# Final exps split around gelu 0 to 2, GpSimd's long operations in halves, the late attention's output added by VectorE in place, and kept masks moved

### What is the reference?

```python
# three layers
scores = leaky(si[:, :, None] + sj[:, None, :] + attn_b[l])      # slope 0.2
attn = softmax(where(mask, scores, -inf), axis=-1)
h = layernorm(x + attn @ x, g1[l], beta1[l])
ff = gelu(h @ W1[l] + b1[l]) @ W2[l] + b2[l]
x = layernorm(h + ff, g2[l], beta2[l])
...
# the whole: x = x + layers(relu(layernorm(x)), adj)
h = relu(layernorm(x))
Wh = h @ W
e = where(adj > 0, leaky(s_i[:, :, None] + s_j[:, None, :]), -9e15)
attention = softmax(e, axis=1)
return x + leaky(attention @ Wh)
```

### Which lines change?

ScalarE runs only the first two of the four final exps at the end of slots 0 and 2, and the other two in the next slot, behind gelu 2 and the first half of the second norm's application. VectorE scales `wh` in two halves, with 1 - 0.2 in the factor. The late output no longer goes through `o_tmp`: where ScalarE scaled, VectorE took a maximum and GpSimd added, VectorE now adds 0.25 times the product to `x_res` and then max(product, 0). GpSimd's operations over 1024 elements are cut into two over 512, and `residual_shift` stands further back. GpSimd waits for the attention's norm before its last `gelu_lo`. The two small scalings by `s_j` stand ahead of the wait for the transposes. `scores_row` stands ahead of `up(4)` in slots that are not late and whose scores are there. Copying the kept masks (ScalarE) is moved behind gelu 5, in slots 2 and 4, and `final_mask` (VectorE) is moved too.

```diff
@@ -276,7 +275,7 @@
                 if not first and k == 3:
                     self.late = (pair * 2 - 1, 1)
 
-                self.keep = {2: (pair * 2, 0), 5 if not last else 4: (pair * 2 + 1, 1)}.get(k)
+                self.keep = {2: (pair * 2, 0), 4: (pair * 2 + 1, 1)}.get(k)
                 self.early_masks = (pair * 2 + 2, 0) if k == 3 and not last else None
                 self.prepare = pair * 2 + 2 + side if layer == LAST and not last else None
                 self.turn = pair * (STEPS - 2) + k - 1
@@ -331,7 +330,7 @@
 
             def store(g, side):
                 for c in range(NC):
-                    sp.wait_ge(o_ready.sem, o_ready.at(g, c + 1))
+                    sp.wait_ge(o_leaky.sem, o_leaky.at(g, c + 1))
                     sp.dma_start(out[g][c * P:(c + 1) * P, :], x_res[:, side, c, :]).then_inc(stored[side].sem, 16)
 
             load_adjacency(0, (0, 1))
@@ -505,12 +504,16 @@
             def final_rows(g, banks):
                 columns_to_rows(banks[1], wh[:, :, D]).then_inc(g_rows.sem, 1)
 
-            def final_out(g, banks, chunks):
-                pe.wait_ge(wh_scaled.sem, wh_scaled.at(g))
+            def final_out(g, banks, chunks, step=None):
                 for c in chunks:
+                    if c < 2 and step is not None:
+
+                        pe.wait_ge(ln2_apply.sem, ln2_apply.at(step, c + 1))
                     if c >= 2:
                         pe.wait_ge(o_leaky.sem, o_leaky.at(g, c - 1))
                     for j in range(NC):
+                        if c == 0 and j % 2 == 0:
+                            pe.wait_ge(wh_scaled.sem, wh_scaled.at(g, j // 2 + 1))
                         last = pe.matmul(banks[c % 2][:, 0:D], probs[:, j, c * P:(c + 1) * P], wh[:, j, 0:D],
                                          start=(j == 0), stop=(j == NC - 1))
                     last.then_inc(o_done.sem, 1)
@@ -540,6 +543,8 @@
                 up(n, layer, 3)
                 down(n, side, layer, 0, s.late[0] if s.late is not None else None, s.masks_in)
                 down(n, side, layer, 1)
+                if s.attend and s.late is None and (s.layer_a > 0 or s.begins):
+                    scores_row(n + 1)
                 up(n, layer, 4)
 
             def slot(s, pair):
@@ -549,12 +554,9 @@
                 graph_a = s.first_x if s.begins else s.ff_graph + 2 if s.ff_graph is not None else None
                 start_of(s, pair)
                 if s.late is not None:
-
-                    pe.wait_ge(ln2_apply.sem, ln2_apply.at(n - 1))
-                    final_out(s.late[0], free, (0, 1))
-                if not soon:
+                    final_out(s.late[0], free, (0, 1), n - 1)
+                if s.late is not None:
                     scores_row(n + 1)
-                if s.late is not None:
                     final_out(s.late[0], free, (2, 3))
                 early_turn = s.final is not None and not soon
                 if early_turn:
@@ -718,21 +720,11 @@
                 act.wait_ge(g_rows.sem, g_rows.at(g))
                 act.activation(low_sb[:, :], banks[1][:, :], ACT.Copy, scale=SLOPE).then_inc(g_low.sem, 1)
 
-            def final_exps(g):
-                for j in range(NC):
+            def final_exps(g, chunks):
+                for j in chunks:
                     act.wait_ge(g_neg.sem, g_neg.at(g, j + 1))
                     act.activation(probs[:, j, :], probs[:, j, :], ACT.Exp, bias=col_neg[:, j:j + 1],
                                    accum_out=col_sum[:, j:j + 1]).then_inc(g_exp.sem, 1)
-
-            def output_low(g, banks):
-                for c in range(NC):
-                    act.wait_ge(o_done.sem, o_done.at(g, c + 1))
-
-                    if c >= 2:
-                        act.wait_ge(o_ready.sem, o_ready.at(g, c - 1))
-                    elif begun(o_ready.at(g - 1)):
-                        act.wait_ge(o_ready.sem, o_ready.at(g - 1))
-                    act.activation(o_tmp[:, c % 2, :], banks[c % 2][:, 0:D], ACT.Copy, scale=SLOPE).then_inc(o_low.sem, 1)
 
             def high_part(i):
                 act.wait_ge(weights_in[i % 2].sem, weights_in[i % 2].at(i // 2))
@@ -760,11 +752,12 @@
                     gelu(n, layer, 2)
                     if not s.begins:
                         ff_apply(n - 1, other, 0)
+                    if s.late is not None:
+                        final_exps(s.late[0], (2, 3))
+                    if not s.begins:
                         ff_apply(n - 1, other, 1)
                     if s.final is not None and s.layer_a > 0:
                         final_apply(*s.final)
-                    if s.keep is not None:
-                        keep_mask(*s.keep)
                     if s.begins:
                         input_apply(s.first_x, 1)
                     gelu(n, layer, 3)
@@ -781,10 +774,8 @@
                         gelu(n, layer, 7)
                         final_wh(s.ff_graph, free)
                         final_low(s.ff_graph, free)
-                        final_exps(s.ff_graph)
+                        final_exps(s.ff_graph, range(NC))
                         continue
-                    if s.late is not None:
-                        output_low(s.late[0], free)
                     if s.final is not None and s.layer_a > 0:
                         final_h(s.final[0], free)
                         final_wh(s.final[0], free)
@@ -796,26 +787,26 @@
                     gelu(n, layer, 5)
                     if s.prepare is not None:
                         input_apply(s.prepare, s.side)
+                    if s.keep is not None:
+                        keep_mask(*s.keep)
                     gelu(n, layer, 6)
                     if s.final is not None:
                         final_low(s.final[0], free)
                     gelu(n, layer, 7)
                     h_split(n + 1, s.layer_a)
                     if s.final is not None:
-                        final_exps(s.final[0])
+                        final_exps(s.final[0], (0, 1))
                     if s.prepare is not None:
                         mask_copies(s.prepare, s.side, free)
 
             each_pair(pair_body)
             ff_apply(B * LAYERS - 1, 1, 0)
             ff_apply(B * LAYERS - 1, 1, 1)
-            output_low(B - 2, acc[0])
             final_apply(B - 1, 1)
             final_h(B - 1, acc[0])
             final_wh(B - 1, acc[0])
             final_low(B - 1, acc[0])
-            final_exps(B - 1)
-            output_low(B - 1, acc[0])
+            final_exps(B - 1, range(NC))
 
 
         @block.vector
@@ -874,9 +865,9 @@
 
             def neighbour_max(n, side):
 
-                dve.wait_ge(sj_bc.sem, sj_bc.at(n))
                 dve.tensor_scalar(s_j8[:, :], s_j, 1.0 - SLOPE, None, ALU.mult)
                 dve.tensor_scalar(s_j2[:, :], s_j, SLOPE, None, ALU.mult)
+                dve.wait_ge(sj_bc.sem, sj_bc.at(n))
                 for c in range(NC):
                     last = dve.tensor_tensor_reduce(junk[:, c * N:(c + 1) * N], ps_t[0][:, :], mask_nat[:, side, c, :],
                                                     1.0, -3e38, ALU.add, ALU.max, s_max[:, c:c + 1])
@@ -973,7 +964,7 @@
                 if follows:
                     gelu_high(n + 1)
                 if late is not None:
-                    final_scale(late)
+                    final_scale(late, 0)
 
                 def half(b):
                     chunks = (2 * b, 2 * b + 1)
@@ -996,6 +987,8 @@
                 if follows and scores is not None:
                     gelu_rest(n + 1, 1)
                 half(1)
+                if late is not None:
+                    final_scale(late, 1)
                 if follows and scores is None:
                     gelu_rest(n + 1, 1)
                 if scores is not None:
@@ -1073,19 +1066,24 @@
                 greatest(NC - 1)
                 negate(NC - 1)
 
-            def final_scale(g):
-                dve.wait_ge(g_exp.sem, g_exp.at(g))
-                dve.reciprocal(col_r[:, :], col_sum[:, :]).then_inc(g_r.sem, 1)
-                dve.wait_ge(g_r.sem, g_r.at(g))
-                for c in range(NC):
-                    last = dve.tensor_scalar(wh[:, c, 0:D], wh[:, c, 0:D], col_r[:, c:c + 1], None, ALU.mult)
+            def final_scale(g, half):
+                chunks = (2 * half, 2 * half + 1)
+                cols = slice(2 * half, 2 * half + 2)
+                dve.wait_ge(g_exp.sem, g_exp.at(g, 2 * half + 2))
+                dve.reciprocal(col_r[:, cols], col_sum[:, cols]).then_inc(g_r.sem, 1)
+                dve.wait_ge(g_r.sem, g_r.at(g, half + 1))
+                for c in chunks:
+                    last = dve.tensor_scalar(wh[:, c, 0:D], wh[:, c, 0:D], col_r[:, c:c + 1], 1.0 - SLOPE, ALU.mult, ALU.mult)
                 last.then_inc(wh_scaled.sem, 1)
 
-            def final_leaky(g, banks, chunks):
+            def final_leaky(g, side, banks, chunks):
                 for c in chunks:
```

(86 more changed lines are left out.)

### Where does the old version spend its time?

One profiled execution on the slowest core, in us unless ns is written; L12 is line 12 of the kernel. 1 busy time (PEld: TensorE's weight loads), 2 busy tenths in 40 slices (PEclk: granted clock), 3 DMA queues, 4 the chain that ended last, 5 costly groups with the idle time before them and its releaser, 6 DMA issues. The chain is left out here.

```text
span 2195.0 us, 30851 instructions
## 1 busy us (share of the span) xinstructions
PE 1917.9 (87%) x11009; PEld 1630.5 (74%) x11009; DVE 1612.7 (73%) x4893; ACT 1245.4 (57%) x1988; POOL 917.4 (42%) x657
## 2 busy tenths in 40 slices
PE   3888888998899988989899898899989998898995
PEld 2677777787777777778778787777777777777873
DVE  6666786778866787777976789677886678776653
ACT  2555555656565555564665655655556555656552
POOL 2344444444433453435434343444443345343542
PEclk9898999999999999999999999999999999999997
DMA  4000100011000110001100011000100011000100
GB/s 153 20 29 20 57 12 6 15 35 34 11 20 1 39 34 6 20 1 40 39 1 20 6 39 34 1 20 20 49 11 20 1 39 30 10 10 1 30 1 20
DMA packets 40481, 52.33 MB, mean 24 GB/s; under 512 B 2910, under 2 KB 30856, under 8 KB 40328
## 3 DMA queue, kind: packets, MB, share of 16 engines
q1 hardware_dynamic: 40328, 50.37, 7.2%
HBM read 41.97 MB, written 8.39 MB: 23 GB/s over the span
## 5 line engine op out<-in xcount | busy, mean ns | idle before, releaser
L482 PE MATMUL acc<-w_hi,gelu_hi 128*128 128x256 f32 x1536 | 480.3, 313 | 2.4 <-DVE gelu_lo L960 2.4
L1241 POOL TENSOR_TENSOR gelu_lo<-g_full,gelu_hi 128x512 fp32r<-128x512 f32 x240 | 311.5, 1304 | 319.9 <-ACT gelu_hi L698 307.1
L482 PE MATMUL acc<-w_hi,gelu_lo 128*128 128x256 f32 x1536 | 442.0, 288 | 0.0
L482 PE MATMUL acc<-w_lo,gelu_hi 128*128 128x256 f32 x1536 | 441.3, 287 | 0.0
L690 ACT ACTIVATE g_full<-ps_u,vec_all 128x512 f32<-128x512 f32 x384 | 259.2, 688 | 314.4 <-PE ps_u L455 188.2
L416 PE MATMUL acc<-x_nat,probs 128*128 128x257 f32 x1536 | 375.2, 394 | 46.3 <-DVE normed L923 24.5
L1210 POOL TENSOR_TENSOR columns<-columns 128x4 f32<-128x4 f32 x128 | 135.9, 1061 | 598.0 <-DVE columns L842 598.0
L416 PEld LDWEIGHTS acc<-x_nat,probs 128*128 128x128 f32 x1536 | 281.6, 192 | 137.1 <-ACT probs L665 44.5
L482 PEld LDWEIGHTS acc<-w_hi,gelu_hi 128*128 128x128 f32 x1536 | 301.7, 196 | 7.5 <-DVE gelu_lo L960 3.3
L482 PEld LDWEIGHTS acc<-w_lo,gelu_hi 128*128 128x128 f32 x1536 | 302.0, 197 | 4.3
L482 PEld LDWEIGHTS acc<-w_hi,gelu_lo 128*128 128x128 f32 x1536 | 299.7, 195 | 0.0
(11 more groups left out here) (124 smaller groups left out, 3725.8 us busy)
## 6 DMA issues: line engine op xcount, KB each, us to landing
adj_in<-adj_dram SPq DMA_DIRECT2D x64, 256.0 KB, 2.7
x_nat<-x_dram SPq DMA_DIRECT2D x16, 512.0 KB, 5.3
x_res<-x_dram SPq DMA_DIRECT2D x16, 512.0 KB, 4.3
out_dram<-x_res SPq DMA_DIRECT2D x64, 128.0 KB, 1.7
x_res<-L_gnn_W_dram SPq DMA_DIRECT2D x5, 1024.0 KB, 5.3
probs<-L_gnn_W_dram SPq DMA_DIRECT2D x1, 1024.0 KB, 9.7
attn_row<-L_gnn_attn_w_dram SPq DMA_DIRECT2D x1, 768.0 KB
g_row<-L_gnn_g_dram SPq DMA_DIRECT2D x1, 384.0 KB
```

Source lines behind the costliest of these rows:

```text
L482: last = pe.matmul(acc[side][c // 2][:, cols:cols + D], h[:, r, tok], w[:, layer, f, :], start=False, stop=(f == FC - 1 and i == 2), skip_ ...
L1241: pool.tensor_tensor(gelu_lo[:, f % RING, :], g_full[:, f % 2, :], gelu_hi[:, f % RING, :].bitcast(F32), ALU.subtract).then_inc(lo_done[0] ...
```

### How long did it take before?

| | |
|---|---|
| median of 3 runs | 2198.04 us |
| lowest, highest | 2192.24, 2198.4 us |
| profiled execution, time and span | 2196.82 us, 2195.0 us |
| TensorE matmuls, busy | 1917.9 us (87%) |
| TensorE weight loads, busy (overlap the matmuls) | 1630.5 us (74%) |
| VectorE, busy | 1612.7 us (73%) |
| ScalarE, busy | 1245.4 us (57%) |
| GpSimd, busy | 917.4 us (42%) |
| granted TensorE clock, mean share of full speed | 0.961 |

### What happened to the run time?

New time over old: 0.9742, so faster.

The changed kernel takes 2139.22 us (median of 4 runs, 2138.81 to 2139.58) where the one before takes 2198.04. The ratio is 0.9742, with a 95% interval of 0.9727 to 0.9756, so it is 2.6% faster, by some 57 to 59 us. The profiled execution has a span of 2136.7 us against 2195.0, and a mean granted clock of 0.966 against 0.961.

A forecast was written before the change was run, and what follows sets the result against it. The prediction took TensorE to bound the kernel, 277 us idle in a span of 2195.0, counting only its waits. Terms of 28 + 25 + 15 + 1 = 69 us, two thirds kept as 46, gave 2152 us, range 2118 to 2186.

The forecast's parts named there:

- The gelu term: TensorE's wait for gelu 0 behind the final exps, 49.5 us: two exps leave in 14 slots, 23 less 8, so 15 us.
- The 8 us: Given back for two table loads of 1.28 us entering ScalarE's stretch around gelu 3, said to have little idle time.
- The term of zero for the residual addition: 64 ScalarE and GpSimd pieces traded for a second VectorE pass, some 35 us busy: zero on the end.
- The norm term of 28 us: Last piece of the attention norm, GpSimd now waiting before its gelu_lo: 28 of TensorE's 38.8 us wait back.
- The bounds' term of 25 us: TensorE's wait for the bounds' rows, 50.8 us: earlier scaling and transposes, halved GpSimd operations, moved masks give 25 back.
- The other side that was named: VectorE and ScalarE push scores, exps and gelus of 14 late slots back 2 us each, nothing else won: about 2212 us.
- The tail, for which I had 1 us: The kernel's end, gaining 1 us from one hop less in the residual addition.
- a sum of 69: All gains together, 28 + 25 + 15 + 1 us; two thirds kept, 46 us, as TensorE meets the next wait sooner.

### Why the prediction held in its total, and where its steps missed

The forecast was 2152 us (2118 to 2186), 46 us faster, and the kernel is 57 to 59 us faster at 2139.2. The total came out, most of its terms did not.

**The main cause.** The two parts that shorten the late slots (slots 1 and 3 of a pair, where the last attention's output is made) have the largest share: the split of the final exps and the late output added by VectorE. With the exps whole again the changed kernel took 2174.1 us, 37 more, and with the late output on the old way through ScalarE and GpSimd 2157.6 us, 20 more. They need each other: the split alone on the old kernel gave 7 us (2188.3). Part of the reason is that its new place for two exps keeps ScalarE busy when TensorE comes to the output, and the old way then held TensorE for 0.9 to 1.2 us a late slot, 15 us in all; the rest was not traced. These numbers can't be added. The second cause is slot 5, shorter by 4.1 us in each pair: with the masks and GpSimd's shift of the residual put back together the kernel took 2155.9 us, 17 more, with the masks alone 2145.8. Put back together, VectorE's mask work in slot 5 lasted 5.30 us beside GpSimd, and TensorE waited 2.99 us for what stands behind it.

**The gelu term was right in mechanism and too small in size.** I took 15 us for the split of the exps: 23 less wait of TensorE for gelu 0, and 8 given back for two more table loads of ScalarE. The wait fell by just these 23 us (49.5 to 26.2). But TensorE waited for nothing in the stretch of the two loads, and I left out the clock. The pause of 2.96 us was followed by a granted clock of 0.50, that is 1.2 GHz, with 11 matmuls in four us; after 1.32 us, in the same slot of the changed kernel, it stayed at 1.00. Yet it also fell after 1.3 us in 9 of the 14 late slots, where it had fallen in 12 of 14 before. Busy time times (1 - clock) is 20 us more with the exps whole than with them split, and TensorE was busy for 1931.6 us instead of 1912.8. So a pause cost more than its length.

The 8 us rested on a reading that ScalarE has little idle time around gelu 3. In the trace before it had 1.93 and 1.15 us within 5 us of each other:

```profile
893.97 0.69 ACT L690 ACTIVATE g_full<-ps_u,vec_all 128x512 f32<-128x512 f32 x1 [1.93 <-PE ps_u L455]
...
897.42 1.02 ACT L671 ACTIVATE normed<-acc,columns 128x256 f32<-128x256 f32 x2 [1.15 <-DVE columns L992]
```

In the changed kernel the two loads of 1.28 us fell beside two down-projections, up-projection 4 and the output, which TensorE had to do anyway. The Trainium skill, "ScalarE: Activation LUTs", under "Table sets: the hidden batching unit", puts one table load at some 2.7 us. Every load in this trace took 1.283 us, and the exp behind one started 1.29 us after the load did (870.94 to 872.23), so the measurement decides.

**The term of zero for the residual addition was wrong.** I took it that trading a ScalarE and a GpSimd piece for a second VectorE pass would not touch the end. In the kernel before TensorE had no wait there, so in the old order that may well have been so; it was not tried. With the exps split, TensorE comes to the output some 2.4 us sooner in the slot, and what counted was which engine was free: in one such slot VectorE had the first chunk done at 877.14 us, while ScalarE was at gelus 3 and 4 until 878.4, and the old way's scaling stands behind these. That was worth 20 us.

**The norm term of 28 us was wrong.** I had counted on 28 us for the attention's last norm instructions, because GpSimd no longer runs its `gelu_lo` beside them. They did get what was promised: in the trace before four took 2.42 us beside it, and after 1.38. But TensorE's wait for them fell by 10 us only (38.8 to 28.6): it went in slots 1 and 5, 9.7 us, and in slot 4 it was 13.6 us before and 15.0 after. There another chain holds the norm: on ScalarE the application of the next input's norm (2.08 us) and the moved copy of the mask (1.90 us), then gelu 6, its `gelu_lo`, GpSimd's `pow`, and only then the norm, 2.51 us late. With the masks put back that wait was 20.0 us, so the copy is 9 of the 28.6. And without GpSimd's wait for the norm the kernel took 2141.8 us, 2 more, which is within the noise: TensorE waited 17 us more at the norm, but 6 less at the bounds, and was busy for 15 us less, more of it at full clock. Why the clock fell less often was not isolated. A wait seen at one place is not what its removal gives.

**The bounds' term of 25 us was wrong in sign for two of its parts.** It was to come from four things: small scalings moved, the row of `s_j` transposed one up-projection earlier, GpSimd's long operations in halves, and masks moved away. TensorE's wait for the bounds fell by 27.5 us, but a new one of 34.6 us, for the node scores `s_both`, came in its place. With the row late again the kernel took 2125.6 us, 12 less; with GpSimd's operations whole again 2117.7, 19 less. I counted the halving as fewer and shorter collisions and did not ask when the halves start. They need only the first half of the norm's application, so in slots 2 and 4 they start 1.2 us sooner, beside the four small VectorE instructions that end in `s_both`: the last two take 0.17 us each when alone, 1.18 and 1.19 beside halves of 1.27 and 1.26. The early row then puts TensorE right behind them. With both taken back the kernel took 2126.6 us, so they are one wait: with whole operations the early row gains some 8 us, with halves it loses 12.

The collisions agree with the Trainium skill, "SBUF — State Buffer", under "SBUF: two separate sides": VectorE and GpSimd share a pair of ports as an exclusive lock, held for a whole instruction; on VectorE's side it concerns operations in a two-port mode and those with two inputs in SBUF, the latter against a GpSimd operation that reads SBUF. The trace agrees: VectorE's dots, which read PSUM, took 0.42 us beside a GpSimd `gelu_lo` of 1.28, while an instruction with two SBUF inputs of 8 elements took 1.18.

**The other side that was named**, ScalarE's table loads and VectorE's second pass pushing the late slots back by 2 us each, did not come: the late slots got 2.8 and 1.7 us shorter. Its figure was mis-added, too: 14 slots by 2 us are 28 us, which gives 2226 and not 2212. The tail, for which I had 1 us, gave 5 (85.6 to 80.4), and slot 5, for which I had no term of its own, gave 24 in all.

**The sum.** I cut a sum of 69 to two thirds for waits that would come back. Two terms too large (norm and bounds) and two too small (exps and residual addition) left the total near, which is luck in good part; the range held it because it was wide enough for that. What is open: the single reversals (37, 20, 17 and 2 us of gain, 12 and 19 of loss) sum to 45 of 57 us, but the parts overlap, as the split alone shows. Moving the small scalings of `s_j` was not tried by itself. Why the clock falls in some slots and not in others of the same kind was not settled either.

### What carries over to other kernels?

Before cutting an operation in halves, ask which wait the first half no longer has, what then stands beside it, and who waits for that: 19 us were lost here by starting sooner. When a stage moves forward, look up which of its engines is free at the new time; the largest gain came from moving the exps and changing the output's engine together, and moving the exps alone gave 7 us. And after a pause of TensorE, read the granted clock of the next stretch before pricing the pause.

### What was not expected of the hardware?

- Around a pause of 2.96 us TensorE's granted clock was 0.66 and then 0.50 in two stretches of 4 us; twelve matmuls that take 3.0 us in the changed kernel took 5.4. A pause of 1.3 us was followed by half clock in 9 of 14 slots of the same kind and by full clock in the others. Over the whole kernel, (1 - mean granted clock) x 2 x span gives 171 us at half clock before and 145 after, and from 93 us (row late again) to 196 us (exps whole again) between the runs. That is not time lost, for TensorE is idle in part of it: its busy time went from 1897.5 to 1931.6 us between the same two runs. Nor does it order the kernels: with the masks and the shift back it was only 95 us, and that kernel is 17 us slower than the changed one, and two executions of the changed kernel with mean granted clocks of 0.966 and 0.970 took 2138.89 and 2138.81 us.
- A VectorE instruction on 4 to 8 elements a partition takes 0.16 us alone and, where it meets a GpSimd operation, can take as long as that: 1.18 beside 1.27, and 2.37 beside 2.40 in the kernel before:

```profile
1071.84 2.40 POOL L1224 TENSOR_TENSOR normed<-normed,g_row 128x1024 f32<-128x1024 f32 x1 [0.53 <-ACT normed L671]
1071.89 2.37 DVE L886 TENSOR_TENSOR columns<-s_both,columns 128x4 f32<-128x4 f32 x1
```
